# A four-layer modulated-convolution network: one wait moves from the projection to the tail, one load precedes a store, and the prologue's loads change queue

**Profile.** One profiled execution on the slowest core, in us unless ns is written; L12 is line 12 of the kernel. 1 busy time (PEld: TensorE's weight loads), 2 busy tenths in 40 slices (PEclk: granted clock), 3 DMA queues, 4 the chain that ended last, 5 costly groups with the idle time before them and its releaser, 6 DMA issues.

```text
span 2150.5 us, 28693 instructions
## 1 busy us (share of the span) xinstructions
PE 1910.1 (89%) x9806; PEld 1578.1 (73%) x9806; DVE 905.6 (42%) x2634; ACT 646.4 (30%) x1169; POOL 82.5 (4%) x140
## 2 busy tenths in 40 slices
PE   1879999868999999997699999999978999999977
PEld 1568777756778777776578888888767888888855
DVE  4335555643333333342544444444463333333234
ACT  0035555423332232320532332223142333323200
POOL 0000000000000000000000000000000000000000
PEclk9979999968999999998799999999989999999975
DMA  6146666322232122225332222222133222222226
GB/s 109 45 101 151 163 144 158 101 70 54 71 81 71 49 69 61 72 64 80 97 71 57 67 66 76 56 67 66 32 123 66 76 71 72 76 76 76 56 88 254
DMA packets 248777, 182.99 MB, mean 85 GB/s; under 512 B 197688, under 2 KB 207960, under 8 KB 248734
## 3 DMA queue, kind: packets, MB, share of 16 engines
q1 hardware_dynamic: 212878, 169.77, 30.3%
q10 hardware_dynamic: 31360, 10.56, 2.1%
q0 software_dynamic: 4496, 2.12, 1.0%
HBM read 108.99 MB, written 44.04 MB: 71 GB/s over the span
## 4 chain that ended last, share of the span: by engine, by line
PE 74%; issue 9%; DVE 7%; DMA 4%; ACT 2%; ACTq 2%; SPq 1%; DVEq 0%; POOL 0%; POOLq 0%
PE ps L812 60%; PE ps L1486 4%; PE ps L891 3%; DMA filt<-filt 2%; PE ps L939 2%; DVE w_lo L1240 2%; DMA out_x<-raw 1%; ACTq L1310 1%; SPq L1073 1%; PE ps L882 1%; DVE tail_lo L1388 1%; PE ps L1353 1%; PE ps L1359 1%; ACT tail_hi L1383 1%; ACTq L1306 1%
## 5 line engine op out<-in xcount | busy, mean ns | idle before, releaser
L812 PE MATMUL ps<-xp_hi,filt 128*128 128x512 f32 x1024 | 340.3, 414 | 28.2 <-DMA filt<-filt 28.2
L812 PE MATMUL ps<-w_hi,y_hi 128*128 128x512 f32 x768 | 317.3, 413 | 0.0
L812 PE MATMUL ps<-w_hi,y_lo 128*128 128x512 f32 x768 | 310.1, 404 | 0.0
L812 PE MATMUL ps<-w_lo,y_hi 128*128 128x512 f32 x768 | 308.8, 402 | 0.0
L812 PEld LDWEIGHTS ps<-xp_hi,filt 128*128 128x128 f32 x1024 | 192.9, 196 | 71.5 <-DMA filt<-filt 29.8
L639 DVE SCALAR_TENSOR_TENSOR xp_lo<-ps,mods_pair,xp_hi 128x512 fp32r<-128x512 f32 x128 | 96.3, 752 | 301.1 <-ACT xp_hi L391 301.1
L391 ACT ACTIVATE xp_hi<-ps,mods_pair 128x512 fp32r<-128x512 f32 x128 | 88.4, 691 | 418.4 <-PE ps L812 418.4
L812 PE MATMUL ps<-xp_lo,filt 128*128 128x512 f32 x512 | 206.5, 403 | 0.0
L812 PEld LDWEIGHTS ps<-w_lo,y_hi 128*128 128x128 f32 x768 | 148.3, 193 | 36.3
L812 PEld LDWEIGHTS ps<-w_hi,y_hi 128*128 128x128 f32 x768 | 150.5, 196 | 32.2
L812 PEld LDWEIGHTS ps<-w_hi,y_lo 128*128 128x128 f32 x768 | 148.5, 193 | 31.6
(11 more groups left out here) (315 smaller groups left out, 3253.2 us busy)
## 6 DMA issues: line engine op xcount, KB each, us to landing
x_in<-x_state SPq DMA_DIRECT2D x96, 256.0 KB, 3.8
x_res<-x_state SPq DMA_DIRECT2D x48, 512.0 KB, 3.8
x_state<-x_res SPq DMA_DIRECT2D x48, 512.0 KB, 2.9
filt<-filt SPq DMA_DIRECT2D x128, 128.0 KB, 2.7
filt<-filt SPq DMA_DIRECT2D x128, 96.0 KB, 2.4
raw<-in_x SPq DMA_DIRECT2D x16, 512.0 KB, 4.9
x_res<-in_x SPq DMA_DIRECT2D x16, 512.0 KB, 4.0
x_state<-raw SPq DMA_DIRECT2D x16, 512.0 KB, 3.0
```

The source lines that it names most:

```text
L812: ins = nc.tensor.matmul(out, st[x0], mv[x1], start=first and t == 0, stop=last and t == 2, **kw)
```

**Timings so far.**

| what | value |
| --- | --- |
| time, median of 3 (lowest to highest) | 2157.19 us (2156.95 to 2157.9) |
| profiled execution, its time / its span | 2152.19 us / 2150.5 us |
| mean granted TensorE clock | 0.931 |
| TensorE matmul busy | 1910.1 us (89%) |
| VectorE busy | 905.6 us (42%) |
| ScalarE busy | 646.4 us (30%) |
| GpSimd busy | 82.5 us (4%) |
| chain that ended last | PE 74%, issue 9%, DVE 7%, DMA 4%, ACT 2%, ACTq 2% |

**Task.**

```python
x = x + _L0_ffn_ref(_L0_cond_ref(x, cond_512, ...), ...)
x = x + _L1_ffn_ref(_L1_cond_ref(x, cond_512, ...), ...)
x = x + _L2_ffn_ref(_L2_cond_ref(x, cond_512, ...), ...)
x = x + _L3_ffn_ref(_L3_cond_ref(x, cond_512, ...), ...)

def _L1_ffn_ref(x, gate, kernel, bias, lora_A, lora_B, lora_A_shared, lora_B_shared):
    # x (32, 64, 1024) seen as 8 batches; 16 adapters of rank 32; kernel 1024 x 1024
    base_out = jnp.matmul(x, kernel) + bias
    A_eff = jnp.einsum('bn,nri->bri', gate, lora_A)
    B_eff = jnp.einsum('bn,nor->bor', gate, lora_B)
    Ax = jnp.einsum('bri,bti->btr', A_eff, x_flat)
    delta_flat = jnp.einsum('bor,btr->bto', B_eff, Ax)
    Ax_s = jnp.einsum('ri,bti->btr', lora_A_shared, x_flat)
    delta_flat = delta_flat + jnp.einsum('or,btr->bto', lora_B_shared, Ax_s)
    return base_out + delta_flat.reshape(...)

def _layer(x, style, w, b, mw, mb, typ):        # one of the four convolutions of a layer
    s = style @ mw.T + mb
    weight = SCALE * w * s[:, None, :, None]
    demod = lax.rsqrt(jnp.sum(weight * weight, axis=(2, 3)) + EPS)
    weight = weight * demod[:, :, None, None]
    ...                                         # same / upsample / same / downsample, then bias
```

**Change tried.** In layer 1 the projection of a group's first step waits for the adapter's load alone; the wait for the split is at the head of that step's `pe_tail`. SyncE issues the next group's `load_mixed` ahead of the wait and the store that end the step. In the prologue, layer 0's feed-forward loads and the adapters' loads are issued by SyncE, behind the convolution weights, with the load of the first pair of `x` between them and ahead of `mix_store`; ScalarE issues only the style's load.

```diff
@@ sp_step
+            if l == 1 and j == 1 and more:
+                load_mixed(sp, i + 1)
             sp.wait_ge(s["dve_o"], pid(l, n) + 2)
             sp.dma_start(xs_rows[n], (x_out if l == 0 else x_res)[:, j, :]).then_inc(stored[j], 16)
-            if l == 1 and j == 1 and more:
-                load_mixed(sp, i + 1)
@@ pe_project
             if l == 1 and j == 0:
                 pe.wait_ge(s["mixed_loaded"], 32 * i + 32)
-                pe.wait_ge(s["mixed_dve"], i + 1)
@@ pe_tail
             pe.wait_ge(s["dve_zt"], pid(l, n) + 1)
+            if l == 1 and j == 0:
+                pe.wait_ge(s["mixed_dve"], i + 1)
@@ block.sync
             load_cond_weights(sp, 0)
             load_cond_rest(sp, 0)
+            ffn_load(sp, 0)
+            sp_load_x(sp, 0, 0)
+            mix_loads(sp)
             mix_store(sp)
             for l in range(LAYERS):
-                sp_load_x(sp, l, 0)
+                if l > 0:
+                    sp_load_x(sp, l, 0)
@@ block.scalar
             act.dma_start(style_nat[:], a["cond_512"]).then_inc(s["style_loaded"], 16)
-            ffn_load(act, 0)
-            mix_loads(act)
```

**Estimate beforehand.** TensorE was taken to bound layer 1's steady steps, the prologue being a serial chain where it mostly waits. 2157 - 59 - 14 gave 2084 us; allowing for smaller waits, 2086 us was likeliest, range 2076 to 2108 us.

**Outcome.** The kernel now needs 3.3% less time.

The changed kernel takes 2085.3 us (median of 4 runs, 2083.45 to 2085.81) against 2157.07 us for the kernel before beside it (2152.84 to 2157.9). The ratio is 0.967, with a 95% interval from 0.9653 to 0.9686: 71.8 us less. The profiled execution has a span of 2083.3 us, 67.2 us less than the profiled one of before. Matmul busy time falls from 1910.1 to 1893.3 us and TensorE's mean granted clock rises from 0.931 to 0.938, with the same 28693 instructions.

What follows compares the result with a forecast made beforehand.

Steps and rivals of the forecast that it cites:

- The main cause: Layer 1, projection waiting for VectorE's `tail_lo`: moving that wait saves 8.4 us per group, 59 us in seven groups.
- The price of the wait: Layer 1, per group: 5.4 us of waiting plus 3.0 us of slower matmuls behind it, 8.4 us.
- Nothing came back at the tail: Layer 1 tail: the product before it lasts over 7 us, so the split is done and no wait returns.
- The load ahead of the store: Layer 1, adapter load issued before the store: the split did not wait for it, so it gains nothing.
- The prologue's sum of 14 us: Prologue: 11 us left from moving load issue to SyncE, plus 2.77 us from loading `x` ahead, together 14 us.
- The loads' new queue: Prologue: with the loads issued on SyncE, the square root comes about 14 us earlier.
- The wait for the last adapter load: Prologue, mixing the adapters: loads start some 4 us later, and the wait takes back 3 us.
- the sum of 11: Prologue: root about 14 us earlier, less 3 us for the adapter load wait, leaves 11 us.
- The first pair of `x`: Prologue: loaded ahead, it removes the 2.77 us that TensorE waited for `x_lo`.
- The 2 us set aside for smaller waits: Whole kernel: freed time may meet smaller waits behind it, so likeliest 2086 us instead of the summed 2084 us.

**Why the prediction came out right, and which of its terms were off.**

The forecast was 2086 us (2076 to 2108) and the kernel takes 2085.3 us, against 2157.07 us before.

- **The main cause, as forecast.** The kernel is faster because TensorE no longer stands still before the first projection of a group in layer 1 until VectorE has split the adapter's second factor. With that wait alone moved behind the large product, the kernel took 2096.66 us, 59.3 us less than the kernel before, of 71.8 us for the whole change. The forecast for this part was 59 us.
- **The price of the wait was its length and its clock, as forecast.** Seven waits of 38.1 us in all make 5.4 us each. The forecast charged the matmuls behind each with 3.0 us more, since the projection took 3.68 us and the next 30 matmuls 8.20 us, where undisturbed ones took 1.88 and 7.00 us. After the change they take 1.93 and 7.05 us, and a group 8.2 us less against the 8.4 us forecast. After 5.4 us almost without work the granted clock was 0.50 and later 1.00. With twenty extra products keeping TensorE busy through the same wait it stayed at 1.00 and the group took 2.7 us less, although the wait was still there. The Trainium skill, "TensorE: Matmul & The Clock Gate", section "Part 1: The HAM clock gate", says that an idle array falls to 1.2 GHz; the traces agree, with 0.50 granted behind the idle wait and 1.00 behind the filled one.
- **Nothing came back at the tail, as forecast.** In the profile after, the split ends at 557.50 us and the first product of the tail starts at 571.20 us, so 13.7 us are to spare. No matmul of the tail waits for `tail_lo`, and a group takes 56.7 instead of 64.9 us.
- **The load ahead of the store is worth nothing, as forecast.** With that order alone changed the kernel took 2156.54 us against 2155.94 us, and the seven waits stayed at 38.1 us. The load had landed about 4 us before ScalarE came to the split.
- **The prologue's sum of 14 us was nearly right, but by luck: two terms in it were wrong by about 3 us each and cancelled.** The loads' new queue was forecast to bring the square root 14 us earlier; it came 17.5 us earlier. Two things were left out. ScalarE's table load, 1.28 us, had stood between its last load and the root, and now runs at 1.44 us, while the engine has nothing else to do. The Trainium skill, "ScalarE: Activation LUTs", section "What ACT_TABLE_LOAD costs", puts the load itself at about 1283 ns; the traces have 1.28 us in both places. And the convolution weights landed sooner, so that VectorE began at 8.46 instead of 10.30 us, the chain up to the root running 1.84 us ahead. The wait for the last adapter load was forecast to take back 3 us and took 6.00 us: the eight issues of these loads lasted 23.09 us from 31.17 us on, instead of 21.63 us from 25.65 us, so they started 5.5 and not 4 us later. The mixing started 11.3 us earlier, as the sum of 11 said.
- **The first pair of `x`: the idle time went as forecast, but two things around it were left out.** The 2.77 us before the first product with `x` are gone. The 33 products up to the end of this pair's took 7.40 instead of 9.25 us: the granted clock was back at 0.88 from 105.0 to 110.3 us, while in the kernel before it was still 0.50 behind the idle time, from 117.0 to 121.5 us. And the second pair of `x`, which is not loaded ahead, now holds TensorE for 1.8 us (1.4 us with the prologue's part alone), where it held it for 0 to 0.75 us in the four profiles with the old prologue. With the prologue's part alone the kernel took 2140.17 us, 15.8 us less (10.1 to 18.3), against a forecast of 14.
- **The 2 us set aside for smaller waits** can't be judged from the times. The two parts measured alone add up to 75.1 us and the whole brought 71.8 us, within the intervals. The traces show one such wait, the 1.8 us for the second pair of `x`. The transposes of the adapters also took longer, 6.54 instead of 5.25 us, after 12.3 instead of 6.1 us of idle time. This is no cost of the change that the runs show: in the four profiles with the old prologue, all with 6.1 us of idle time, they took 5.25, 5.28, 6.54 and 6.64 us, and with the prologue's part alone 5.78 us.

**What to carry to other kernels.**

Put a wait at the first instruction that reads the data, not at the head of the stage it belongs to: here the projection never read the split factor, and the tail that does came 13.7 us after the split was done. Price a wait of TensorE at its idle time plus the slow matmuls behind it, by comparing them with the same matmuls elsewhere in the step; here that was 5.4 + 3.0 us. An engine that issues the prologue's loads can hold up its own first computation, its table load included, but moving them also moves the load that is needed last: here the first computation came 17.5 us earlier, and 6.0 us of that went to the wait for the last load.

**What the runs showed of the hardware that was not expected.**

- Work that is thrown away made the kernel faster: 160 products that nobody reads cut 16.3 us, because TensorE stayed at full clock through seven waits that were still there. In the last group, which had no such wait, the same twenty products took 7.12 us and lost 3.1 us in all, since they started at the low clock (0.50 granted from 950.4 to 955.0 us, 1.00 from 957.6 us on).
- Issuing loads can take most of the time until they have landed: the eight loads of `mix_b`, 256 KB each, held ScalarE for 21.63 us and, in the kernel after, SyncE for 23.09 us, while a load of `x`, 512 KB, took 0.64 us to issue (median) and a copy of the filter, 128 KB, 0.63 us. What makes the difference, no run shows. The Trainium skill, "DMA: Bandwidth & Descriptors", section "Issuing engines are not separate DMA queues", calls the time to initiate a DMA "usually small relative to the DMA itself". It was not so for these loads: the issues took from 31.17 to 54.26 us, and the last load landed at 57.40 us, 4.72 us after its own issue began.
